# Norms of the spectra on four 32-wide column tiles, the rows sent through DRAM, and VectorE's long pieces moved within the slots

### What does this kernel compute?

```python
def attn(x, W_q, W_kv, W_o):                 # x: [8, 2048, 2048], 16 heads of 128
    q  = (x @ W_q.T).reshape(B, S, H, hd)
    kv = (x @ W_kv.T).reshape(B, S, H, hd)
    qf, kvf = fft(q, axis=-1), fft(kv, axis=-1)
    qf  = qf  / sqrt(sum(abs(qf) ** 2, axis=-1, keepdims=True))
    kvf = kvf / sqrt(sum(abs(kvf) ** 2, axis=-1, keepdims=True))
    kvf = cumsum(kvf, axis=1)                # over the tokens
    return ifft(qf * kvf, axis=-1).real.reshape(B, S, D) @ W_o.T
x = x + layernorm(attn(layernorm(x), W_q, W_kv, W_o))
x = x + layernorm(ffn(layernorm(x), ...))    # x @ W.T + b + top-2 of 8 LoRA updates
```

### What does the change do?

For sets 2 to 14 the squares' sums of the four slots of a set are kept in one buffer SQS of 2048 columns. In the first slot of the next set, four matmuls with 32 columns of BONES (48 to 79, 16 of either head) write the norms of the four slots to four quarters of the partitions of bank 7. One Ln and one Exp of 128x512 follow. The result (bf16) is stored to DRAM in 4 pieces and loaded back in 8 pieces to 128 partitions x 2048 tokens, and one VectorE multiplication of 128x4096 in the third slot normalizes the whole set. Sets 0 and 1 keep the way of before with other buffers, the last set (15) too, by slots. VectorE's long pieces run in the fourth slot and the first slot of the next set and are issued before the slot's centring instead of at the slot's end; weights of one kind are centred in the third slot instead of the fourth. After the last projection one scan is left that had been done before; 14 matmuls of the output projection (tile 1, quarter 1) are moved ahead of the last sum.

```diff
--- before.py
+++ after.py
@@ -121,6 +121,7 @@
 
     x1s_d = nc.dram_tensor("x1s", [S, D], BF16, kind="Internal")
     wos_d = nc.dram_tensor("wos", [128, 4 * 8192], BF16, kind="Internal")
+    inv_d = nc.dram_tensor("invs", [NSET, 32, 2048], BF16, kind="Internal")
     out_d = nc.dram_tensor("out", [S, D], F32, kind="ExternalOutput")
 
     XT = nc.alloc_sbuf_tensor("XT", [128, 32768], BF16)
@@ -128,6 +129,7 @@
     WK = nc.alloc_sbuf_tensor("WK", [128, 39936], BF16)
     XTF = XT.bitcast(F32)
     WKF = WK.bitcast(F32)
+    VHF = VH.bitcast(F32)
 
     PHIT = nc.alloc_sbuf_tensor("PHIT", [HD, HD], BF16)
     PSI = nc.alloc_sbuf_tensor("PSI", [HD, HD], BF16)
@@ -142,10 +144,17 @@
     QT = WK[:, 24576:28672]
     KT2 = VH[:, 10 * 2048:12 * 2048]
     KC = WK[:, 28672:32768]
-    SQ2 = [WK[:, 32768 + i * 1536:32768 + i * 1536 + 1024] for i in range(2)]
-    SQS = [WK[:, 33792 + i * 1536:33792 + i * 1536 + 512] for i in range(2)]
-    LNT = [WKF[:, 17920 + i * 512:17920 + (i + 1) * 512] for i in range(2)]
-    INV = [WK[:, 37888 + i * 512:37888 + (i + 1) * 512] for i in range(2)]
+    SQ2 = WK[:, 32768:33792]
+    LNT = WKF[:, 17920:18432]
+    SQS = WK[:, 33792:35840]
+    INVP = WK[:, 39424:39936]
+    INVB = WK[:, 37376:39424]
+    SQ2E = [VH[:, 8192 + i * 1024:8192 + (i + 1) * 1024] for i in range(2)]
+    SQSE = [VH[:, 10240 + i * 512:10240 + (i + 1) * 512] for i in range(2)]
+    INVE = [VH[:, 11264 + i * 512:11264 + (i + 1) * 512] for i in range(2)]
+    LNTE = [VHF[:, 6144 + i * 512:6144 + (i + 1) * 512] for i in range(2)]
     T1A = VH[:, 14 * 2048:16 * 2048]
     T1B = WK[:, 0:4096]
     STG = [VH[:, 12 * 2048:13 * 2048], VH[:, 13 * 2048:14 * 2048]]
@@ -343,8 +352,10 @@
     slot_done = {}
     evac_tok = {}
     sq_tok = {}
-    norm_tok = [None, None]
-    inv_free = [None, None]
+    norm_tok = [None]
+    inv_free = [None]
+    early_tok = [None, None]
+    early_free = [None, None]
     kt_free = [None]
     qt_free = [None]
     block_last = {}
@@ -392,35 +403,104 @@
     def square(i):
         s, b = slots[i]
         src = spec(s).rearrange("p (r t) -> p r t", r=2)[:, :, b * 512:(b + 1) * 512]
-        sq = SQ2[i % 2]
-        dve.wait(evac_tok[i], norm_tok[i % 2])
+        if s < 2:
+            sq, dst, before = SQ2E[i % 2], SQSE[i % 2], early_tok[i % 2]
+        else:
+            sq, dst, before = SQ2, SQS[:, b * 512:(b + 1) * 512], norm_tok[0]
+        dve.drain()
+        dve.wait(evac_tok[i], before)
         dve.do(lambda e: e.tensor_mul(sq.rearrange("p (r t) -> p r t", r=2), src, src))
         dve.drain()
-        sq_tok[i] = dve.mark(lambda e: e.tensor_add(SQS[i % 2], sq[:, 0:512], sq[:, 512:1024]))
-    def norm(i):
-        b = 7
-        pe.wait(t_bones, sq_tok[i], bank_free[b])
-        norm_tok[i % 2] = pe.mark(lambda e: e.matmul(bank(b), BONES[:, :], SQS[i % 2],
-                                                     start=True, stop=True))
-    inv_tok = {}
-    def invert(i):
-        b = 7
-        act.wait(norm_tok[i % 2])
-        bank_free[b] = act.mark(lambda e: e.activation(LNT[i % 2], bank(b), AF.Ln))
+        sq_tok[i] = dve.mark(lambda e: e.tensor_add(dst, sq[:, 0:512], sq[:, 512:1024]))
+    def norm_early(i):
+        pe.wait(t_bones, sq_tok[i], bank_free[7])
+        early_tok[i % 2] = pe.mark(lambda e: e.matmul(bank(7), BONES[:, :], SQSE[i % 2],
+                                                      start=True, stop=True))
+        act.wait(early_tok[i % 2])
+        bank_free[7] = act.mark(lambda e: e.activation(LNTE[i % 2], bank(7), AF.Ln))
         act.drain()
-        act.wait(inv_free[i % 2])
-        inv_tok[i] = act.mark(lambda e: e.activation(INV[i % 2], LNT[i % 2], AF.Exp, scale=-0.5))
-    def normalize(i):
+        act.wait(early_free[i % 2])
+        inv_tok[i] = act.mark(lambda e: e.activation(INVE[i % 2], LNTE[i % 2], AF.Exp, scale=-0.5))
+    def normalize_early(i):
         s, b = slots[i]
         t = spec(s).rearrange("p (r t) -> p r t", r=2)[:, :, b * 512:(b + 1) * 512]
-        inv = INV[i % 2][:, None, :].broadcast_to([128, 2, 512])
+        inv = INVE[i % 2][:, None, :].broadcast_to([128, 2, 512])
         dve.wait(inv_tok[i])
-        inv_free[i % 2] = dve.mark(lambda e: e.tensor_mul(t, t, inv))
+        early_free[i % 2] = dve.mark(lambda e: e.tensor_mul(t, t, inv))
+        dve.drain()
+    def last_slots(s):
+        return [i for i, (q, _) in enumerate(slots) if q == s]
+    def norm(s):
+        pe.wait(t_bones, bank_free[7], *[sq_tok[i] for i in last_slots(s)])
+        for b in range(4):
+            def mm(e, b=b):
+                return e.matmul(PS[32 * b:32 * b + 32, 7 * 512:8 * 512], BONES[:, 48:80],
+                                SQS[:, b * 512:(b + 1) * 512], start=True, stop=True,
+                                tile_position=(0, 32 * b))
+            if b == 3:
+                norm_tok[0] = pe.mark(mm)
+            else:
+                pe.do(mm)
+    inv_tok = {}
+    l_inv_out = Landing(nc, "inv_out")
+    l_inv = Landing(nc, "inv")
+    inv_landed = {}
+    def invert(s):
+        act.wait(norm_tok[0])
+        bank_free[7] = act.mark(lambda e: e.activation(LNT, bank(7), AF.Ln))
+        act.drain()
+        act.wait(inv_landed.get(s - 1))
+        inv_tok[s] = act.mark(lambda e: e.activation(INVP, LNT, AF.Exp, scale=-0.5))
+        sp.wait(inv_tok[s])
+        rows = inv_d.ap()[s]
+        for b in range(4):
+            t_out = l_inv_out.start(sp, rows[:, b * 512:(b + 1) * 512],
+                                            INVP[32 * b:32 * b + 32, :])
+        sp.wait(t_out)
+        sp.wait(inv_free[0])
+        for p in range(0, 128, 16):
+            h = 16 * (p // 64)
+            inv_landed[s] = l_inv.start(sp, INVB[p:p + 16, :], rows[h:h + 16, :])
+    INVL = VH[:, 15 * 2048:16 * 2048]
+    def norm_last(i):
+        b = slots[i][1]
+        pe.wait(sq_tok[i], bank_free[7])
+        norm_tok[0] = pe.mark(lambda e: e.matmul(bank(7), BONES[:, :], SQS[:, b * 512:(b + 1) * 512],
+                                                 start=True, stop=True))
+        act.wait(norm_tok[0])
+        bank_free[7] = act.mark(lambda e: e.activation(LNT, bank(7), AF.Ln))
+        act.drain()
+        act.wait(vh_ready[13])
+        inv_tok[i] = act.mark(lambda e: e.activation(INVL[:, b * 512:(b + 1) * 512], LNT, AF.Exp, scale=-0.5))
+    def normalize_last(i):
+        s, b = slots[i]
+        t = spec(s).rearrange("p (r t) -> p r t", r=2)[:, :, b * 512:(b + 1) * 512]
+        inv = INVL[:, None, b * 512:(b + 1) * 512].broadcast_to([128, 2, 512])
+        dve.wait(inv_tok[i])
+        dve.do(lambda e: e.tensor_mul(t, t, inv))
+        dve.drain()
+    def normalize(s):
+        t = spec(s).rearrange("p (r t) -> p r t", r=2)
+        inv = INVB[:, None, :].broadcast_to([128, 2, 2048])
+        dve.wait(inv_landed[s])
+        inv_free[0] = dve.mark(lambda e: e.tensor_mul(t, t, inv))
         dve.drain()
 
     vh_ready = {}
@@ -459,15 +539,13 @@
 
     pieces = []
 
-    def queue_pieces(i):
-        s, b = slots[i]
-        if b == 3:
-            p = s // 2
-            if s % 2 == 0:
-                pieces.extend([[(scan, p, 0)], [(scan, p, 1)]])
-            else:
-                pieces.extend([[(product, p, 0), (product, p, 1)], [(product, p, 2), (product, p, 3)]])
+    def queue_pieces(s):
+        p = s // 2
+        if s % 2 == 0:
+            pieces.extend([[(scan, p, 0)], [(scan, p, 1)]])
+        else:
+            pieces.extend([[(product, p, 0), (product, p, 1)], [(product, p, 2), (product, p, 3)]])
 
     def long_piece():
         if pieces:
@@ -526,15 +604,13 @@
                 for g in range(4):
                     fold_w(first[3], g, both(g))
             if b >= 1 and k == 0:
-                norm(i0 - 2)
-                invert(i0 - 2)
-                normalize(i0 - 2)
+                norm_early(i0 - 2)
+                normalize_early(i0 - 2)
             if k >= lag:
                 part(i1, k - lag)
             if b >= 1 and k == n // 2 - 1:
-                norm(i1 - 2)
-                invert(i1 - 2)
-                normalize(i1 - 2)
+                norm_early(i1 - 2)
+                normalize_early(i1 - 2)
             if b == 3 and 5 <= k < 7:
                 for g in (2 * k - 10, 2 * k - 9):
                     fold_w(("w", 2, 1), g, both(g))
@@ -551,8 +627,7 @@
         for k in range(n - lag, n):
             part(i1, k)
         if b == 3:
-            norm(i0)
-            invert(i0)
+            norm_early(i0)
 
     whole = [(r, c) for r in range(2) for c in range(NCH)]
     for i, (s, b) in enumerate(slots):
@@ -565,7 +640,7 @@
             fold = ("w", s + 1, b)
         if b == 0 and s + 1 < NSET:
             cent = ("w", s + 1, 1)
-        if b == 3 and s + 2 < NSET:
+        if b == 2 and s + 2 < NSET:
             cent = ("w", s + 2, 0)
         if b >= 2 and s <= 9:
             out_head = 2 * (s - 2) + b - 2
@@ -581,11 +656,26 @@
             fills.append((16, lambda: center(cent)))
```

(41 more changed lines are left out.)

### What did one profiled run look like?

The page is one execution under the profiler, slowest core; times in us unless marked ns, Lnnn a source line. Parts: engine busy times, 40 slices in busy tenths (PEclk is TensorE's granted clock), DMA queues, the critical chain, the costliest instruction groups (busy, mean ns, idle before and its releaser), DMA issues.

```text
span 1003.0 us, 14075 instructions; the slowest of 8 cores (1000.5 to 1003.0 us)
## 1 busy us (share of the span) xinstructions
PE 976.0 (97%) x5089; PEld 468.6 (47%) x5089; DVE 592.1 (59%) x856; ACT 340.6 (34%) x570; POOL 59.3 (6%) x114
## 2 busy tenths in 40 slices
PE   3999999999999999999999999999999999999996
PEld 2445444444444444444444444444444444444443
DVE  2135655445654466555468777667766656656566
ACT  5255766676667745555330000000000000000001
POOL 7000000000000000000001100000000000000000
PEclk9999999999999999999999999999999999999999
DMA  9996554665565222210089879889885324243232
GB/s 131 167 166 110 100 90 85 110 112 85 87 114 106 64 43 42 43 26 18 1 290 179 181 149 147 149 151 163 132 174 178 95 95 126 64 127 98 91 105 84
DMA packets 66964, 112.23 MB, mean 112 GB/s; under 512 B 37328, under 2 KB 45776, under 8 KB 64336
## 3 DMA queue, kind: packets, MB, share of 16 engines
q0 software_dynamic: 15840, 51.42, 34.4%
q1 hardware_dynamic: 51056, 59.91, 20.8%
HBM read 120.79 MB, written 33.55 MB: 154 GB/s over the span
## 4 chain that ended last, share of the span: by engine, by line
PE 92%; DMA 6%; POOL 1%; ACT 0%; DVE 0%; issue 0%; DVEq 0%; ACTq 0%; another core or an unknown queue 0%; POOLq 0%
PE PS L365 40%; PE PS L645 22%; PE PS L832 22%; DMA XT<-xt 5%; PE PS L299 3%; PE PS L784 2%; PE PS L323 1%; PE PS L839 1%; PE PS L404 1%; DMA WK<-wkv 1%; POOL XT L98 1%; PE PS L880 0%; ACT WK L260 0%; POOL WK L98 0%; ACT XT L912 0%
## 5 line engine op out<-in xcount | busy, mean ns | idle before, releaser
L365 PE MATMUL PS<-XT,WK 128*128 128x512 bf16 x2048 | 481.8, 380 | 2.0 <-DMA XT<-xt 2.0
L365 PEld LDWEIGHTS PS<-XT,WK 128*128 128x128 bf16 x2048 | 195.7, 98 | 219.2 <-issue 5.2
L645 PE MATMUL PS<-XT,VH 128*128 128x512 bf16 x1024 | 221.3, 379 | 0.0
L832 PE MATMUL PS<-WK,VH 128*128 128x512 bf16 x819 | 186.9, 379 | 0.0
L645 PEld LDWEIGHTS PS<-XT,VH 128*128 128x128 bf16 x1024 | 100.2, 98 | 120.7
L397 DVE TENSOR_TENSOR WK<-WK 128x1024 bf16<-128x1024 bf16 x60 | 41.5, 692 | 150.7 <-ACT WK L389 150.1
L832 PEld LDWEIGHTS PS<-WK,VH 128*128 128x128 bf16 x819 | 78.9, 98 | 91.0
L657 ACT ACTIVATE SM<-SM 128x1 f32<-128x1 f32 x48 | 14.2, 295 | 260.8 <-DVE SM L693 107.6
L281 ACT ACTIVATE WK<-PS 128x512 bf16<-128x512 f32 x116 | 68.2, 591 | 63.4 <-PE PS L299 62.0
L389 ACT ACTIVATE WK<-PS 128x1024 bf16<-128x1024 f32 x60 | 61.4, 1024 | 31.8 <-PE PS L365 28.3
L848 DVE TENSOR_TENSOR XT<-PS,XT 128x1024 f32<-128x1024 f32 x31 | 37.9, 1223 | 52.0 <-PE PS L815 47.9
(11 more groups left out here) (83 smaller groups left out, 622.0 us busy)
## 6 DMA issues: line engine op xcount, KB each, us to landing
out<-XT SPq DMA_DIRECT2D x15, 1024.0 KB, 5.4
WK<-wkv POOLq DMA_DIRECT2D x16, 512.0 KB, 6.3
WK<-wq POOLq DMA_DIRECT2D x16, 512.0 KB, 6.4
WK<-wot POOLq DMA_DIRECT2D x16, 512.0 KB, 8.4
wos<-VH SPq DMA_DIRECT2D x32, 256.0 KB, 9.0
XT<-wos SPq DMA_DIRECT2D x4, 2048.0 KB, 9.9
WK<-x POOLq DMA_DIRECT2D x16, 512.0 KB, 8.1
x1s<-WK SPq DMA_DIRECT2D x16, 512.0 KB, 5.7
```

The costliest lines, as they stand in the source:

```text
L365: return e.matmul(bank(bk + r), WF[s % 3][:, c * 256 + r * 128:c * 256 + (r + 1) * 128], XT[:, b * 8192 + c * 512:b * 8192 + (c + 1) * 512 ...
L645: return e.matmul(bank(bk), VH[:, c * 2048 + t * 128:c * 2048 + (t + 1) * 128], XT[:, nn * 8192 + c * 512:nn * 8192 + (c + 1) * 512], star ...
L832: pe.do(lambda e, c=c: e.matmul(bank(bk), VH[:, c * 2048 + t * 128:c * 2048 + (t + 1) * 128], wchunk(c, nn * 512, (nn + 1) * 512), start=( ...
```

### What were the times without the change?

| | us |
|---|---|
| median of 3 runs | 1005.2 (1004.21 to 1005.55) |
| the profiled execution, its own time | 1004.66 |
| span of the profiled execution, slowest core | 1003.0 |
| spans of the 8 cores | 1000.5 to 1003.0 |
| TensorE busy | 976.0 (97%) |
| VectorE busy | 592.1 (59%) |
| ScalarE busy | 340.6 (34%) |
| mean granted clock of TensorE, by core | 0.996 to 0.998 |

### What did the forecast say?

TensorE was taken to bound the kernel where the change acts. Thirteen groups, 13 x (0.88 - 0.32) = 7.3 us less on TensorE, with nothing new holding it up, gave 998.2 us, range 996.3 to 1002.8.

### What happened to the run time?

The edit hardly moved the run time (+0.25%).

| | before | after |
|---|---|---|
| median | 1005.18 us (12 runs) | 1007.46 us (1006.3 to 1008.26, 12 runs) |
| ratio to before, 95% interval | | 1.0025 (1.0016 to 1.0034) |
| spans of cores 0 to 7, profiled execution | 1002.2, 1003.0, 1002.7, 1001.3, 1002.0, 1002.7, 1002.1, 1000.5 | 1003.2, 996.7, 1005.9, 998.4, 997.8, 1004.6, 1004.4, 997.0 |
| TensorE busy, slowest core | 976.0 us | 967.6 us |

The kernel is 2.3 us slower by the medians. The medians leave nothing out; a few executions of some kernels, here and in the experiments, were disturbed (three of the 12 of the kernel before, up to 1140.85 us), and the ratios are taken without them. The row of spans says more than the median: four cores end 2 to 4 us earlier than any of before, at 997.5 us on average against 1002.1, and four end later.

A forecast was written before the change was run, and what follows sets the result against it.

The forecast's parts named there:

- TensorE bounds the kernel: Where the change acts, TensorE sets the time and waits only at the start; 52 norm matmuls cost its stream 11.4 us.
- A group of four tiles: On TensorE, four 32-column tiles run side by side: 0.22 us plus about 0.1 for three starts, 0.32 instead of 0.88.
- The norms' way through DRAM: Norms travel to DRAM and back with more than a slot of about 8 us for it; only VectorE waits.
- The scan in the first slot: In a set's first slot VectorE runs a 4.42 us scan, then centres weights by about 317.5; the fold runs at 318.26.
- the bad case: Tiles run one after another, the first-slot scan delays folds 0.3 us a set; some 1009 us; slower given chance 0.06.
- The scan behind the last squares: At the projections' end a moved scan makes the last sum end about 3 us later; 14 matmuls (3.0 us) cover it.
- The way to the other side: Tiles run serially at 0.22 us each with exposed weight loads, folds 0.3 us late a set; some 1009 us; slower 0.06.

### Why was the prediction wrong?

The forecast was 998.2 us (996.3 to 1002.8), a gain of 7 us; measured were 1007.46 us against 1005.18, a loss of 2.3.

The loss has two causes of nearly the same size, and both come from the norms' way and VectorE's new order, not from the tiles.

**The main cause**, by a small margin, is the late reload of W_o with the fold applied, which the output projection reads. SyncE's queue holds the DRAM round trip of set 14's norms ahead of it: stores, a wait for their landing, eight loads, and only then the reload, at 506.0 us on the slowest core, 13.5 us ahead of the output projection instead of 21.2. The reload moves 2 MB quarters at some 271 GB/s and its third quarter, wanted 6.7 us after the output projection's start, landed 9.7 us after it (on core 1 of the kernel before 2.9), so TensorE waited 3.0 us there and up to 4.4 in all on other cores, and where the clock then fell to 1.2 GHz that cost some 1.6 us more. With set 14 normed without DRAM and all else as changed, the kernel took 1003.07 us, 4.4 less. And the kernel before, with nothing altered but this reload 7 us later, took 1011.59 us against 1004.84.

**The second cause** is weights centred too late. With centring put ahead of VectorE's long work, the changed kernel took 1003.62 us, 3.8 less. That this is less than 4.4 is not clear of noise: both kernels stand at 0.9988 of the time before (intervals 0.9975 to 1.0001 and 0.9978 to 0.9999). With both mended it took 999.98. Of the 9.3 us between forecast and measurement some 7.5 are thus the two causes and 1.7 the groups of tiles, which saved 5.6 us and not 7.3.

Step by step:

- *TensorE bounds the kernel; the matmuls saved are worth their stream time.* Right. With both causes taken away the output projection began at 514.6 to 515.4 us instead of 519.3 to 521.4, and the kernel was 4.9 us faster than before (999.98 against 1004.84).
- *A group of four tiles costs 0.32 us, so 13 x 0.56 = 7.3 us are saved.* Right in kind, off in size: the group costs 0.43 us, as much as two full matmuls, 0.10 of it ahead of the group. It was not the starts of the further tiles, put at 0.1 us: all four tiles together last 0.01 us longer than one. What is saved is the other half of 0.86 us, 13 x 0.43 = 5.6 us. Even with no new wait the time would have been about 999.6, not 998.2.
- *The norms' way through DRAM has more than a slot of time, and VectorE alone waits for them.* This step failed, twice. First, it looked only at who reads the data, not at the queue that carries the transfers: SyncE issued nothing else while it waited for the stores, and the reload stood behind. Second, the round trip was set against a slot's 8 us and never priced. It took 14.5 us on an early core and 17.3 on a late one in the one instance compared, where VectorE was ready after some 11; on the late core it was held up 6.1 us and passed that on. VectorE was held up like this in 12 of 13 sets, 60.5 us in all on the slowest core; by itself this cost TensorE nothing, only what stood behind it in VectorE's queue did: with both causes mended VectorE still waited for norms, up to 31.6 us on a core, and TensorE had no wait for centred weights left but those of the first 25 us.
- *The scan in the first slot just fits: weights centred at 317.5 us, wanted at 318.26.* This failed in some sets. The sum was made for one set of one core with every earlier step on time. It did hold on the early cores of the profiled execution in every set but set 2. In that set's first slot every core waited 1.04 us at about 95 us, as the weights were wanted 6.4 us after the squares began and not 7.4 as in the set summed. The late cores waited two or three times more; in the case followed up this was because the norms had come late from DRAM. I had set 0.3 us a set for this only in the bad case; the run with centring first puts the whole at 3.8 us.
- *The scan behind the last squares is covered by the 14 matmuls taken forward.* Right: on all 8 cores of the changed kernel TensorE has no wait for the last products. On core 1, which did not stand waiting for the reload either, they end at 532.3 us, and the matmuls ran without a gap from 518.7.
- *The way to the other side: tiles one after another and folds 0.3 us later in each set, some 1009 us.* Its time came near by luck: the tiles overlapped, and the reload was not among the things thought of. Late folds were thought of, as 0.3 us in every set and not as one full microsecond at 95 us and more on cores with slow transfers.

One more thing made the loss visible at all. The time is that of the slowest core. In each pair of neighbouring cores one has transfers that land more slowly (8.5 against 6.5 us for the same 512 KB). Before, TensorE waited for none of these, and the spans lay within 2.5 us. Now the reload hangs on DMA landings, and so does the centring of a set that was held up by its norms, and the changed kernel's cores split: the early ones had spans of 996.7 to 998.4 us, 4.6 us less than before on average, the late ones 1003.2 to 1005.9.

### What carries over to other kernels?

When a change puts a transfer with a wait for its landing into an engine's queue, look at what that queue does next, and how much slack the next large transfer has; here a queue that was 7 us late at one point cost 4.4 us, most of the 5.6 us that thirteen cheaper matmul groups save. Put short work that another engine needs (here 0.9 us of centring) ahead of long work in an in-order queue, above all ahead of anything that waits for a DMA. And price a new wait on a DMA on the core whose transfers land slowest, since that core sets the time.

### What did the runs show of the hardware?

- Within the pairs of cores (0-1, 2-3, 4-5, 6-7) one core's transfers land slower: the loads of W_o, 512 KB each, in 7.6 to 8.5 us (median) against 6.1 to 6.5, in the kernel before as in the changed one. Of the 24 pairs in the six traces, one shows hardly any difference (6.4 and 6.7 us). Which of the two cores it is changes from run to run. That the two share something is what the pairing suggests; no run here shows what. The Trainium skill (HBM Reference, Specifications (TRN2)) says that the two cores of a domain share its HBM bandwidth; it does not say that one gets the better of it.
- Norms of 32 x 2048 bf16 (128 KB), stored to DRAM in 4 pieces and loaded back in 8 of 64 KB, needed 14.5 and 17.3 us from the first store's issue to their first use, for which VectorE stood ready on both cores. The eight loads alone took 4.7 us to issue on the late core.
- Four 128x512 matmuls in four 32-wide column tiles, alone in a stream of full matmuls, cost that stream 0.43 us, twice a full matmul.
- TensorE's granted clock fell from 2.4 to 1.2 GHz around waits of 2.98 and 3.28 us (cores 2 and 5 of the changed kernel), on core 2 just after the wait and on core 5 in its last half microsecond, and was back 3.4 us later. It did not fall at waits of 3.59 and 3.53 us (cores 0 and 6). With centring put first it fell after a wait of 2.21 us (core 3) and not after one of 3.30 (core 7). The length of the wait alone did not decide it.
